# Preparing quantized weights: transposes by the DMA engines' crossbar replaced by transposes on TensorE

## The chip, the cores and the metric

One Trainium2 chip, 8 cores. Each core runs the same program on its own sequence of the batch of 8 and exchanges nothing with the others; the weights are given whole to each core. The metric is the device time of the slowest core in microseconds (us).

## The reference

```python
# x: (8, 4096, 1024); W_qkv (1024, 3072), W_o (1024, 1024); w1 (4096, 1024), w2 (1024, 4096)
x = x + layernorm(linear_attention(layernorm(x), W_qkv, W_o))     # chunked, causal, 16 heads
x = x + layernorm(ffn(layernorm(x)))

def act_quant(x):
    scale = 127.0 / clip(max(abs(x), axis=-1), EPS)
    return clip(round(x * scale), -128, 127), scale
def weight_quant(w):
    scale = 1.0 / clip(mean(abs(w)), EPS)
    return clip(round(w * scale), -1, 1), scale
def qlinear(x, w, b):
    xq, sx = act_quant(x); wq, sw = weight_quant(w)
    return einsum('bsd,hd->bsh', xq, wq) / (sx * sw) + b
def ffn(x):   # after its own layernorm with gamma, beta
    return qlinear(gelu(qlinear(h, w1, b1)), w2, b2)
```

What matters here is `weight_quant`: w1 and w2 are scaled by the mean of their absolute values and rounded to -1, 0, 1. The products contract over the second dimension of w1 and of w2, which TensorE wants on the partitions, so both weights have to be transposed too.

## The kernel before

Each core first prepares the weights, then runs four segments of eight tiles of 128 tokens. In a segment the attention of all eight tiles comes first (lines 410 to 760), then the feed-forward part of all eight.

The preparation begins with the loads of the attention weights (cast to bf16 in SBUF and written back to DRAM), the masks and the float32 identity `identf` (line 254). Then `prep_w(1)` and `prep_w(2)` run one after the other. Each has two passes over its weight:

- The mean. Eight loads of 2 MB, into two alternating halves `pw_f` and `pw_f2` of the float32 scratch, each reduced by VectorE (line 292). Two one-column matmuls sum over the partitions and spread the result; VectorE works out the scale (lines 315 to 321).
- Quantize and transpose. The weight is loaded again in tiles: w1 in 32 tiles of 128 x 1024 (512 KB), w2 in 16 tiles of 128 x 2048 (1 MB). VectorE runs `quant3` on each (lines 324, 326, 328): scale and add a large constant for rounding, subtract it, clamp and write as bf16. SyncE issues a transposing DMA for each tile, SBUF to SBUF. POOL then stores the transposed tile to DRAM with a cast to fp8, into `w1qs` or `w2qs`, from where each segment loads the whole quantized weight later.

This second pass goes by batches. For w1 a batch is eight tiles: POOL issues eight loads, VectorE quantizes four, SyncE transposes these four, POOL stores them, and the same for the other four. The next batch's loads stand in POOL's program behind the stores of the last. For w2 a batch is four tiles, quantized in one go, transposed and stored two by two.

All ordinary DMAs go through `gd_dma` (line 167), issued by POOL. It rotates over eight semaphores and waits, before reusing one, for the DMA eight calls earlier. All transposing DMAs go through `tp_dma` (line 179), issued by SyncE. With `TP_EXCLUSIVE` set, a transposing DMA waits until all ordinary ones issued so far have landed and until the transposing one before it has, and an ordinary one waits for all transposing ones before it. Each engine runs its instructions in the order in which the program issues them to it. `vo` puts a drain of VectorE between its operations. `pe_mark` and `ac_mark` let one instruction signal its end.

The lines that the change touches are in `prep_w`, from the block after `quant3` to its end. After `prep_w(2)` come the loads of the first two activation tiles (`a_load`), which POOL issues behind the last stores, the first layer norm, and the first matmuls at 695 us.

Of the kernel before, what the change touches and what calls it, by code (L numbers as in the profile page):

```python
# [9 lines left out]
BF16 = mybir.dt.bfloat16  # L10
# [17 lines left out]
def build(NT=4096, NSEG=4):  # L28
# [22 lines left out]
    SB = lambda n, sh, dt=F32: es.enter_context(nc.sbuf_tensor(n, sh, dt))  # L51
# [4 lines left out]
    bbt = SB("bbt", [128, D])  # L56
    mask4 = SB("mask4", [128, 4, 128], BF16)
    identf = SB("identf", [128, 128], F32)
    b1r = SB("b1r", [1, HID], BF16)
    b2r = SB("b2r", [1, D], BF16)  # L60
    s1rowr = SB("s1rowr", [1, 2, 128], BF16)
# [73 lines left out]
    pw_b = bv(0, 4096)  # L135
# [62 lines left out]
    def ac_mark(inst):  # L198
        cnt["ac"] += 1
        inst.then_inc(s_ac, 1)  # L200
# [39 lines left out]
    for n2 in range(2):  # L240
# [12 lines left out]
    vmemset("pilm", swc[:, 4:5], 0.75)  # L253
    vo("identf", ["iid"], lambda: V.tensor_scalar(
        out=identf[:], in0=iid[:], scalar1=0, scalar2=None, op0=ALU.is_equal))
    for j in range(4):
        vo("mask4", ["iid"], lambda j=j: V.tensor_scalar(
            out=mask4[:, j, :], in0=iid[:], scalar1=0, scalar2=None, op0=ALU.is_ge))
    vo("pil", ["pilm"], lambda: V.tensor_scalar(
        out=swc[:, 4:5], in0=swc[:, 4:5], scalar1=C52, scalar2=C52,  # L260
# [3 lines left out]
        out=mw[:], in0=swc[:, 4:5], scalar1=C52, scalar2=M32,  # L264
# [1 line left out]
    vmemset("epsm", epsv[:], EPS)  # L266
    vmemset("Ssbm", S_sb[:], 0)
    vmemset("Scrm", S_cr[:], 0)
    dv_inc()

    def prep_w(which):
        wsrc_t = (w1_h.rearrange("(a p) n -> p a n", p=128) if which == 1
                  else w2_h.rearrange("(a p) n -> p a n", p=128))
# [3 lines left out]
        wdst = w1q_h if which == 1 else w2q_h  # L277
# [5 lines left out]
        for i in range(nld):  # L283
# [4 lines left out]
            if i >= 2:  # L288
# [4 lines left out]
                out=pacc[:, i:i + 1], in_=dv,  # L293
# [4 lines left out]
            out=pacc[:, 34:35], in_=pacc[:, 0:nld], axis=AX.X, op=ALU.add))  # L298
# [17 lines left out]
            out=pacc[:, 36:37], in0=pacc[:, 35:36], scalar1=1.0 / (nt * 128 * cols),  # L316
# [3 lines left out]
            out=pacc[:, 37:38], in0=sw_s, scalar1=127.0, scalar2=None, op0=ALU.mult))  # L320
        vo("inv", ["s127"], lambda: V.reciprocal(out=inv_s, in_=pacc[:, 37:38]))
        dv_inc(); ms[f"prep_mean_{which}"] = cnt["dv"]
        def quant3(tag, fb, bb):
            vo(f"{tag}a", [], lambda b=fb: V.tensor_scalar(  # L324
                out=b, in0=b, scalar1=sw_s, scalar2=mw[:], op0=ALU.mult, op1=ALU.add))
            vo(f"{tag}b", [f"{tag}a"], lambda b=fb: V.tensor_scalar(
                out=b, in0=b, scalar1=mw[:], scalar2=None, op0=ALU.subtract))
            vo(f"{tag}c", [f"{tag}b"], lambda b=fb, o=bb: V.tensor_scalar(
                out=o, in0=b, scalar1=-1.0, scalar2=1.0, op0=ALU.max, op1=ALU.min))
        sth = {}  # L330
        if which == 1:
            fsl = ([pw_f[:, j * 1024:(j + 1) * 1024] for j in range(4)]
                   + [pw_f2[:, j * 1024:(j + 1) * 1024] for j in range(4)])
            bsl = [pw_b[:, j * 1024:(j + 1) * 1024] for j in range(4)]
            tsl = ([pw_t1[:, j * 8:(j + 1) * 8, :] for j in range(2)]
                   + [pw_t1b[:, j * 8:(j + 1) * 8, :] for j in range(2)])
            for b in range(4):
                if b == 0:
                    GP.wait_ge(s_dv, ms[f"prep_mean_{which}"])
                else:  # L340
                    GP.wait_ge(s_dv, ms[f"prep_qh_{which}_{b-1}_1"])
                hl = [gd_dma(fsl[j], wsrc_t[:, b * 8 + j, :]) for j in range(8)]
                for half in range(2):
                    for j4 in range(4):
                        j = half * 4 + j4
                        wait_gd(V, hl[j])
                        if j4 == 0 and (b > 0 or half > 0):
                            pb, ph = (b, 0) if half else (b - 1, 1)
                            V.wait_ge(s_tp, ms[f"prep_tph_{which}_{pb}_{ph}"])
                        quant3(f"q{which}_{b}_{half}_{j4}", fsl[j], bsl[j4])  # L350
                    dv_inc(); ms[f"prep_qh_{which}_{b}_{half}"] = cnt["dv"]
                    SY.wait_ge(s_dv, cnt["dv"])
                    if b > 0 or half > 0:
                        pb, ph = (b, 0) if half else (b - 1, 1)
                        for j4 in range(4):
                            wait_gd(SY, sth[(pb, ph, j4)])
                    for j4 in range(4):
                        tp_dma(tsl[j4], bsl[j4])
                    ms[f"prep_tph_{which}_{b}_{half}"] = cnt["tp"]
                    for j4 in range(4):  # L360
                        t = b * 8 + half * 4 + j4
                        sth[(b, half, j4)] = gd_dma(
                            wdst[:, :, t * 128:(t + 1) * 128], tsl[j4])
        else:
            fsl = [pw_f[:, 0:2048], pw_f[:, 2048:4096],
                   pw_f2[:, 0:2048], pw_f2[:, 2048:4096]]
            bsl = [pw_b[:, 0:2048], pw_b[:, 2048:4096],
                   pw_bh[:, 0:2048], pw_bh[:, 2048:4096]]
            tsl = [pw_t2[:, 0:16, :], pw_t2[:, 16:32, :]]
            for b in range(4):  # L370
                if b == 0:
                    GP.wait_ge(s_dv, ms[f"prep_mean_{which}"])
                else:
                    GP.wait_ge(s_dv, ms[f"prep_qh_{which}_{b-1}_0"])
                hl = []
                for j in range(4):
                    ht = b * 4 + j
                    hl.append(gd_dma(
                        fsl[j], wsrc_t[:, ht // 2, (ht % 2) * 2048:(ht % 2) * 2048 + 2048]))
                for j in range(4):  # L380
                    wait_gd(V, hl[j])
                    if j == 0:
                        if b > 0:
                            V.wait_ge(s_tp, ms[f"prep_tph_{which}_{b-1}_1"])
                        else:
                            V.wait_ge(s_tp, ms["prep_tph_1_3_1"])
                    quant3(f"q{which}_{b}_0_{j}", fsl[j], bsl[j])
                dv_inc(); ms[f"prep_qh_{which}_{b}_0"] = cnt["dv"]
                for sub in range(2):
                    SY.wait_ge(s_dv, ms[f"prep_qh_{which}_{b}_0"])  # L390
                    if b > 0 or sub > 0:
                        pb, ph = (b, 0) if sub else (b - 1, 1)
                        for j2 in range(2):
                            wait_gd(SY, sth[(pb, ph, j2)])
                    for j2 in range(2):
                        tp_dma(tsl[j2], bsl[sub * 2 + j2])
                    ms[f"prep_tph_{which}_{b}_{sub}"] = cnt["tp"]
                    for j2 in range(2):
                        ht = b * 4 + sub * 2 + j2
                        i_, hh = ht // 2, ht % 2  # L400
                        sth[(b, sub, j2)] = gd_dma(
                            wdst[:, hh * 16:(hh + 1) * 16, i_ * 128:(i_ + 1) * 128],
                            tsl[j2])
    prep_w(1)
    prep_w(2)
    ms["prep_dv"] = cnt["dv"]
# [648 lines left out]
```

## Time and profile before

| | |
|---|---|
| median of the 2 runs | 3936.82 us (3934.98 to 3938.65) |
| the profiled execution's own time | 3935.87 us |
| span of its slowest core (core 2) | 3934.3 us |
| spans of the 8 cores | 3890.5 to 3934.3 us |
| mean granted TensorE clock | 0.793 to 0.798 |
| busy on core 2 | TensorE 1981.2 us, VectorE 1527.7 us, ScalarE 644.5 us, POOL 132.7 us |
| start of the quantize pass of w1 | 157.48 us |
| start of the mean pass of w2 | 390.46 us |
| start of the quantize pass of w2 | 459.08 us |
| issue of the first activation load | 679.38 us |
| first matmul of attention | 695.32 us |

The table's last rows are times from the start of core 2's span. In the rows that follow, engines are PE (TensorE matmuls), PEld (its weight loads), DVE (VectorE), ACT (ScalarE), POOL (GpSimd) and SPq (SyncE's queue). `L324` is line 324 of the kernel. `af` is the float32 scratch, `abf` the bf16 scratch, `pb` the PSUM banks, `w` a weight in DRAM. A row's idle time is the gap on its engine ahead of it, with what ended it; "DVEq" and the like is another engine's signal. A share of DMA time above 100% comes from packets that overlap on an engine.

### The profile page before, as it was taken

How to read it: one execution, taken by the hardware profiler on the slowest of the kernel's cores; microseconds unless marked ns; L12 is line 12 of the kernel's file. 1: busy time of each engine (PE TensorE's matmuls, PEld its weight loads, DVE VectorE, ACT ScalarE, POOL GpSimd, SP SyncE). 2: the span in 40 equal slices, each digit the busy share in tenths (PEclk: the TensorE clock that was granted, in tenths of full speed). 3: DMA queues.
4: the chain of work that ended last, by engine and by line, in shares of the span. 5: the costliest groups of instructions: out<-in, count | busy, mean ns of one | idle time of the engine just before them, and what ended most of it. 6: DMA issues, size and time to landing. Idle time of an engine off the chain costs nothing.

```text
span 3934.3 us, 32760 instructions; the slowest of 8 cores (3890.5 to 3934.3 us)
## 1 busy us (share of the span) xinstructions
PE 1981.2 (50%) x10092; PEld 938.6 (24%) x10128; DVE 1527.7 (39%) x2491; ACT 644.5 (16%) x1057; POOL 132.7 (3%) x203
## 2 busy tenths in 40 slices
PE   0000000676466654764666537657566367646665
PEld 0000000443122222432222214422222144312222
DVE  0522522334544432344544413344443233454443
ACT  0000000122221211221221112212122122222111
POOL 0112011000000000000000000000000000000000
PEclk9999999767787876667888867668778676778787
DMA  9676677011311013113111131122112301131101
GB/s 201 200 136 103 225 139 117 21 31 25 102 33 36 21 46 111 26 33 94 29 33 38 30 118 25 33 77 52 27 30 38 123 22 30 25 102 32 38 19 46
DMA packets 400206, 262.21 MB, mean 67 GB/s; under 512 B 371344, under 2 KB 371360, under 8 KB 395936
## 3 DMA queue, kind: packets, MB, share of 16 engines
q0 software_dynamic: 97440, 184.58, 17.4%
q1 hardware_dynamic: 302592, 75.53, 10.4%
q8 instruction: 83, 1.36, 0.1%
q14 instruction: 91, 0.75, 0.1%
HBM read 159.41 MB, written 33.55 MB: 49 GB/s over the span
## 4 chain that ended last, share of the span: by engine, by line
PE 38%; DMA 26%; DVE 17%; ACT 9%; issue 7%; DVEq 2%; POOL 1%; SPq 0%; another core or an unknown queue 0%; ACTq 0%; POOLq 0%; PEldq 0%; PEld 0%
PE pb L955 13%; PE pb L873 13%; DMA abf<-abf 9%; DMA af<-w 5%; PE pb L477 5%; DMA af<-x 5%; DMA w2q_t<-w2qs 3%; PE pb L484 3%; PE pb L876 2%; DMA out<-x 2%; DVEq L205 1%; DMA wqkv_t<-w_qkv 1%; DVE abf L565 1%; DVE af L558 1%; ACT abf L453 1%
## 5 line engine op out<-in xcount | busy, mean ns | idle before, releaser
L873 PE MATMUL pb<-w1q_t,abf 128*128 128x512 fp8e4 x2048 | 528.8, 405 | 321.2 <-DMA abf<-abf 308.9
L955 PE MATMUL pb<-w2q_t,abf 128*128 128x512 fp8e4 x2048 | 517.5, 417 | 295.8 <-ACT s2rowr L944 262.6
L477 PE MATMUL pb<-abf,wqkv_t 128*128 128x128 bf16 x2048 | 188.5, 281 | 449.9 <-DMA abf<-abf 449.9
L955 PEld LDWEIGHTS pb<-w2q_t,abf 128*128 128x128 bf16 x2048 | 211.2, 105 | 584.6 <-issue 395.0
L888 DVE TENSOR_REDUCE khs<-af 128x1 f32<-128x1024 f32 x128 | 156.2, 1220 | 478.8 <-ACT af L884 453.5
L873 PEld LDWEIGHTS pb<-w1q_t,abf 128*128 128x128 bf16 x2048 | 188.6, 102 | 588.2 <-issue 426.9
L477 PEld LDWEIGHTS pb<-abf,wqkv_t 128*128 128x128 bf16 x2048 | 183.9, 132 | 453.7 <-issue 453.7
L301 PE MATMUL pb<-onesc,af 128*1 128x1 f32 x4 | 0.4, 163 | 443.0 <-DVEq L192 443.0
L884 ACT ACTIVATE af<-pb,scal 128x512 f32<-128x512 f32 x256 | 161.9, 683 | 274.7 <-PE pb L876 269.2
L513 DVE TENSOR_REDUCE khs<-pb 128x8 f32<-128x512 f32 x32 | 22.1, 692 | 391.4 <-ACT af L494 391.4
L324 DVE TENSOR_SCALAR af<-af,swc,mw 128x1024 f32<-128x1024 f32 (+1 forms) x48 | 47.8, 996 | 264.2 <-DMA af<-w 206.8
L292 DVE TENSOR_REDUCE af<-af 128x1 f32<-128x4096 f32 x16 | 70.7, 4420 | 159.8 <-DMA af<-w 159.8
L589 PE MATMUL pb<-abf 64*128 64x128 bf16 x256 | 19.6, 301 | 217.6 <-ACT af L712 189.3
L988 DVE RECIPROCAL scal<-scal 128x1 f32<-128x1 f32 x32 | 5.2, 164 | 318.4 <-ACT scal L984 318.4
L683 PE MATMUL pb<-wo_t,abf 128*128 128x512 bf16 x508 | 120.6, 392 | 3.5 <-DVEq L192 3.5
L968 ACT ACTIVATE af<-pb,scal 128x512 f32<-128x512 f32 x32 | 22.0, 687 | 578.6 <-PE pb L959 578.6
L502 PE MATMUL pb<-wqkv_t,abf 128*128 128x512 bf16 x512 | 115.7, 379 | 0.0
L916 DVE TENSOR_SCALAR af<-af,scal,mw 128x1024 f32<-128x1024 f32 x128 | 104.0, 813 | 24.1 <-issue 19.8
L484 PE MATMUL pb<-wqkv_t,abf 128*128 128x512 bf16 x480 | 108.8, 379 | 1.7
L301 PEld LDWEIGHTS pb<-onesc,af 128*1 128x1 f32 x4 | 0.2, 80 | 444.6 <-issue 444.6
L436 ACT ACTIVATE scal<-mv,epsv 128x1 f32<-128x1 f32 x32 | 9.4, 294 | 574.8 <-DVEq L192 574.8
L920 DVE TENSOR_SCALAR abf<-af,mw 128x1024 bf16<-128x1024 f32 x128 | 96.4, 753 | 11.0 <-issue 1.3
(155 smaller groups left out, 2514.2 us busy)
## 6 DMA issues: line engine op xcount, KB each, us to landing
af<-w POOLq DMA_DIRECT2D x16, 2048.0 KB, 9.2
wqkv_t<-qkvs POOLq DMA_DIRECT2D x3, 6144.0 KB, 24.5
af<-w POOLq DMA_DIRECT2D x32, 512.0 KB, 11.3
af<-w POOLq DMA_DIRECT2D x16, 1024.0 KB, 13.4
af<-x POOLq DMA_DIRECT2D x32, 512.0 KB, 3.6
w1q_t<-w1qs POOLq DMA_DIRECT2D x4, 4096.0 KB, 16.2
w2q_t<-w2qs POOLq DMA_DIRECT2D x4, 4096.0 KB, 27.9
out<-x POOLq DMA_DIRECT2D x32, 512.0 KB, 2.9
```

The lines of the kernel that those rows point to most:

```text
L292: vo(f"pa{i}", [], lambda i=i, dv=dstv: V.tensor_reduce(out=pacc[:, i:i + 1], in_=dv, axis=(AX.XY if per > 1 else AX.X), op=ALU.add, apply ...
L477: mi = PE.matmul(pq, lhsT=wqkv[:, kk, m * 128:(m + 1) * 128], rhs=hf[:, kk, :], start=(kk == 0), stop=(kk == 7))
L484: mi = PE.matmul(Bk[2 + n2][:, :], lhsT=hf[:, kk, :], rhs=wqkv[:, kk, 1024 + n2 * 512:1536 + n2 * 512], start=(kk == 0), stop=(kk == 7))
L502: mi = PE.matmul(Bk[vh][:, :], lhsT=hf[:, kk, :], rhs=wqkv[:, kk, 2048 + vh * 512:2560 + vh * 512], start=(kk == 0), stop=(kk == 7))
L683: mi = PE.matmul(Bk[4 + n2][:, :], lhsT=yfm[:, kk, :], rhs=wo[:, kk, n2 * 512:n2 * 512 + 512], start=(kk == 0), stop=(kk == 7))
L873: PE.matmul(Bk[bb0 + n2][:, :], lhsT=xf[:, kk, :], rhs=w1q[:, kk, hs0:hs0 + 512], start=(kk == 0), stop=False)
L876: mi = PE.matmul(Bk[bb0 + n2][:, :], lhsT=s1rowr[:, sl, :], rhs=b1r[:, hs0:hs0 + 512], start=False, stop=True)
L884: ai = A.activation(out=g_sb[:, hs0:hs0 + 512], in_=Bk[bb0 + n2][:], func=AF.Gelu, scale=scal[:, r, SL_DQ1:SL_DQ1 + 1])
L888: vo(f"qp{slab}", [], lambda slab=slab: V.tensor_reduce(out=khs[:, r, 60 + slab:61 + slab], in_=g_sb[:, slab * 1024:(slab + 1) * 1024], ax ...
L916: vo(f"y2{hh}", ["s2"], lambda hh=hh: V.tensor_scalar(out=y2, in0=g_sb[:, hh * 1024:(hh + 1) * 1024], scalar1=scal[:, r, SL_S2:SL_S2 + 1], ...
L920: vo(f"xq2{hh}", [f"y2{hh}"], lambda hh=hh: V.tensor_scalar(out=xq2_tm[:, hh * 1024:(hh + 1) * 1024], in0=y2, scalar1=mw[:], scalar2=None, ...
L955: mi = PE.matmul(Bk[4 + n2][:, :], lhsT=xq2_fm[:, kk, :], rhs=w2q[:, kk, n2 * 512:n2 * 512 + 512], start=(kk == 0), stop=False)
```

## The change

The transposing DMAs of `prep_w` are gone. A tile is quantized in place, in float32, and TensorE transposes it in blocks of 128 x 128 against `identf` into PSUM banks 5 and 6, four blocks to a bank. ScalarE copies each full bank to the bf16 tile that POOL stores: two copies for a w1 tile, four for a w2 tile. The batches are gone too: the program is written tile by tile, so that POOL's order is load, wait for ScalarE's last copy, store, and then the next tile's load. A bf16 identity `identb` is made and not used. The mean pass and all that follows the preparation are as they were.

```diff
@@ identity
     vo("identf", ["iid"], lambda: V.tensor_scalar(
         out=identf[:], in0=iid[:], scalar1=0, scalar2=None, op0=ALU.is_equal))
+    vo("identb", ["identf"], lambda: V.tensor_copy(out=identb[:], in_=identf[:]))
@@ prep_w, which == 1
-            for b in range(4):
-                if b == 0:
-                    GP.wait_ge(s_dv, ms[f"prep_mean_{which}"])
-                else:
-                    GP.wait_ge(s_dv, ms[f"prep_qh_{which}_{b-1}_1"])
-                hl = [gd_dma(fsl[j], wsrc_t[:, b * 8 + j, :]) for j in range(8)]
-                for half in range(2):
-                    for j4 in range(4):
-                        j = half * 4 + j4
-                        wait_gd(V, hl[j])
-                        if j4 == 0 and (b > 0 or half > 0):
-                            pb, ph = (b, 0) if half else (b - 1, 1)
-                            V.wait_ge(s_tp, ms[f"prep_tph_{which}_{pb}_{ph}"])
-                        quant3(f"q{which}_{b}_{half}_{j4}", fsl[j], bsl[j4])
-                    dv_inc(); ms[f"prep_qh_{which}_{b}_{half}"] = cnt["dv"]
-                    SY.wait_ge(s_dv, cnt["dv"])
-                    if b > 0 or half > 0:
-                        pb, ph = (b, 0) if half else (b - 1, 1)
-                        for j4 in range(4):
-                            wait_gd(SY, sth[(pb, ph, j4)])
-                    for j4 in range(4):
-                        tp_dma(tsl[j4], bsl[j4])
-                    ms[f"prep_tph_{which}_{b}_{half}"] = cnt["tp"]
-                    for j4 in range(4):
-                        t = b * 8 + half * 4 + j4
-                        sth[(b, half, j4)] = gd_dma(
-                            wdst[:, :, t * 128:(t + 1) * 128], tsl[j4])
+            for t in range(32):
+                s4, s8 = t % 4, t % 8
+                if t >= 8:
+                    GP.wait_ge(s_pe, ms[f"prep_pt_{which}_{t-8}"])
+                elif t == 0:
+                    GP.wait_ge(s_dv, ms[f"prep_mean_{which}"])
+                ld = gd_dma(fsl[s8], wsrc_t[:, t, :])
+                wait_gd(V, ld)
+                quant3(f"q{which}_{t}", fsl[s8], fsl[s8])
+                dv_inc(); ms[f"prep_q_{which}_{t}"] = cnt["dv"]
+                PE.wait_ge(s_dv, cnt["dv"])
+                for grp in range(2):
+                    bank = 5 + grp
+                    if t >= 1:
+                        PE.wait_ge(s_ac, ms[f"prep_ev_{which}_{t-1}_{grp}"])
+                    for q in range(4):
+                        c = grp * 4 + q
+                        mi = PE.transpose(Bk[bank][:, q * 128:(q + 1) * 128],
+                                          in_=fsl[s8][:, c * 128:(c + 1) * 128],
+                                          identity=identf[:])
+                    pe_mark(mi); ms[f"prep_pt_{which}_{t}_{grp}"] = cnt["pe"]
+                    A.wait_ge(s_pe, cnt["pe"])
+                    if grp == 0 and t >= 4:
+                        wait_gd(A, sth[t - 4])
+                    ai = A.copy(out=tsl[s4][:, grp * 4:(grp + 1) * 4, :],
+                                in_=Bk[bank][:].rearrange("p (a n) -> p a n", a=4))
+                    ac_mark(ai); ms[f"prep_ev_{which}_{t}_{grp}"] = cnt["ac"]
+                ms[f"prep_pt_{which}_{t}"] = ms[f"prep_pt_{which}_{t}_1"]
+                GP.wait_ge(s_ac, ms[f"prep_ev_{which}_{t}_1"])
+                sth[t] = gd_dma(wdst[:, :, t * 128:(t + 1) * 128], tsl[s4])
```

The branch for w2 is changed in the same way: 16 tiles `ht`, four load buffers, four groups of four transposes each over banks 5 and 6 in turn, two store buffers, and at its end

```diff
+                ms[f"prep_pt_{which}_{ht}"] = ms[f"prep_pt2_{ht}_3"]
+                GP.wait_ge(s_ac, ms[f"prep_ev_{which}_{ht}_3"])
+                sth[ht] = gd_dma(
+                    wdst[:, hh * 16:(hh + 1) * 16, i_ * 128:(i_ + 1) * 128],
+                    tsl[ht % 2])
```

## Rows read from the trace of the kernel before

**Rows 1.** Busy time by stage, core 2: the quantize passes of w1 and of w2.
```profile
core 2: us, PE busy (x) PEld busy (x) DVE busy (x) ACT busy (x) POOL busy (x), PEclk, DMA share, GB/s
...
157.48:390.46 232.98, 0.00 (x0) 0.00 (x0) 74.50 (x96) 0.00 (x0) 45.30 (x65) 1.00 0.68 125
...
459.08:679.38 220.30, 0.00 (x0) 0.00 (x0) 61.76 (x48) 0.00 (x0) 26.98 (x33) 1.00 0.70 131
```

**Rows 2.** Waits in these two stages: us in total, times, longest us.
```profile
POOL w1qs L167 <- DMA abf<-abf: 184.0, 8, 27.2
...
POOL w2qs L167 <- DMA abf<-abf: 193.2, 8, 34.3
```

**Rows 3.** Timeline around w1's first batch: start us, us, what, idle ahead of it.
```profile
196.21 0.69 DVE L328 TENSOR_SCALAR abf<-af 128x1024 bf16<-128x1024 f32 x1
...
210.62 3.46 POOL L167 DMA_DIRECT2D w1qs<-abf  x4 [19.99 <-DMA abf<-abf]
213.85 3.42 POOL L167 DMA_DIRECT2D af<-w  x6
```

**Rows 4.** POOL's issues of the stores: ns minimum, median, maximum.
```profile
L167 POOL DMA_DIRECT2D w1qs<-abf x32: 842/983/1153, 186.9 to 389.7; - x32
L167 POOL DMA_DIRECT2D w2qs<-abf x16: 1143/1158/1175, 491.9 to 678.2; - x16
```

**Rows 5.** DMA issues, 750 to 760 us: size, median us to landing.
```profile
af<-x POOLq DMA_DIRECT2D x1, 512.0 KB, 3.6
```

**Rows 6.** DMA busy tenths, 40 slices: 754.5 to 759, 186 to 198, 491 to 500.2 us.
```profile
DMA  0000000000007597569889798841000000000000
...
DMA  0000000099998999999999999940000000000000
...
DMA  0000000000009999999999999999999999950000
```

**Rows 7.** The first eight loads of w1's quantize pass.
```profile
DMA to landing us min/median/max: 5.3/9.8/12.3
```

**Rows 8.** Timeline, w2's second batch: load issue, first quantize.
```profile
511.96 2.16 POOL L167 DMA_DIRECT2D af<-w  x4
522.04 1.34 DVE L324 TENSOR_SCALAR af<-af,swc,mw 128x2048 f32<-128x2048 f32 x1 [39.80 <-DMA af<-w]
```

**Rows 9.** VectorE's float32 passes by form: busy us, mean ns.
```profile
L324 DVE TENSOR_SCALAR af<-af,swc,mw 128x1024 f32<-128x1024 f32 x32 | 26.2, 820 | 136.8 <-DMA af<-w 80.2 <-DMA abf<-abf 54.8
L326 DVE TENSOR_SCALAR af<-af,mw 128x1024 f32<-128x1024 f32 x32 | 25.3, 791 | 2.5
...
L324 DVE TENSOR_SCALAR af<-af,swc,mw 128x2048 f32<-128x2048 f32 x16 | 21.5, 1346 | 127.5 <-DMA af<-w 126.6
L326 DVE TENSOR_SCALAR af<-af,mw 128x2048 f32<-128x2048 f32 x16 | 20.6, 1286 | 1.2
```

**Rows 10.** Two lines of float32 work on TensorE: ns minimum, median, maximum.
```profile
L843 PE MATMUL pb<-identf,scal x32: 270/270/373, 1011.0 to 3835.9; 128*1 128x128 f32 x32
...
L241 PE MATMUL pb<-gb,onesr x4: 1056/1056/1187, 4.6 to 9.0; 1*128 1x512 f32 x4
```

**Rows 11.** Busy time by stretch around one transpose; granted clock third from the end.
```profile
1010.00:1012.00 2.00, 0.37 (x1) 0.08 (x1) 1.76 (x3) 0.25 (x1) 0.00 (x0) 0.50 1.15 377
```

**Rows 12.** Timeline of TensorE: that transpose, and float32 weight loads at the start.
```profile
1010.98 0.37 PE L843 MATMUL pb<-identf,scal 128*1 128x128 f32 x1 [21.39 <-DVEq L192]
...
7.28 0.33 PEld L241 LDWEIGHTS pb<-gb,onesr 1*128 1x128 f32 x1 [0.52 <-issue]
8.13 0.33 PEld L241 LDWEIGHTS pb<-gb,onesr 1*128 1x128 f32 x1 [0.52 <-issue]
```

**Rows 13.** ScalarE's copy of one PSUM bank to bf16: ns.
```profile
L489 ACT CAST abf<-pb x32: 585/585/586, 701.8 to 3412.6; 128x512 bf16<-128x512 f32 x32
```

**Rows 14.** Timeline of w2's mean pass: from VectorE's end to POOL's issue.
```profile
403.65 4.42 DVE L292 TENSOR_REDUCE af<-af 128x1 f32<-128x4096 f32 x1 [30.31 <-DMA af<-w]
408.77 0.53 POOL L167 DMA_DIRECT2D af<-w  x1 [16.82 <-DVEq L192]
```

**Rows 15.** Timeline at the start: the float32 identity.
```profile
1.99 0.23 DVE L254 TENSOR_SCALAR identf<-iid 128x128 f32<-128x128 int32 x1
```

More of the change, by code:

```diff
@@ L58, in build @@
     identf = SB("identf", [128, 128], F32)
+    identb = SB("identb", [128, 128], BF16)
     b1r = SB("b1r", [1, HID], BF16)
@@ L268, in build @@
     vmemset("Scrm", S_cr[:], 0)
-    dv_inc()
+    dv_inc(); ms["dv_identb"] = cnt["dv"]
     def prep_w(which):
@@ L333, in prep_w @@
                    + [pw_f2[:, j * 1024:(j + 1) * 1024] for j in range(4)])
-            bsl = [pw_b[:, j * 1024:(j + 1) * 1024] for j in range(4)]
             tsl = ([pw_t1[:, j * 8:(j + 1) * 8, :] for j in range(2)]
                    + [pw_t1b[:, j * 8:(j + 1) * 8, :] for j in range(2)])
-            for b in range(4):
-                if b == 0:
-                    GP.wait_ge(s_dv, ms[f"prep_mean_{which}"])
-                else:
-                    GP.wait_ge(s_dv, ms[f"prep_qh_{which}_{b-1}_1"])
-                hl = [gd_dma(fsl[j], wsrc_t[:, b * 8 + j, :]) for j in range(8)]
-                for half in range(2):
-                    for j4 in range(4):
-                        j = half * 4 + j4
-                        wait_gd(V, hl[j])
-                        if j4 == 0 and (b > 0 or half > 0):
-                            pb, ph = (b, 0) if half else (b - 1, 1)
-                            V.wait_ge(s_tp, ms[f"prep_tph_{which}_{pb}_{ph}"])
-                        quant3(f"q{which}_{b}_{half}_{j4}", fsl[j], bsl[j4])
-                    dv_inc(); ms[f"prep_qh_{which}_{b}_{half}"] = cnt["dv"]
-                    SY.wait_ge(s_dv, cnt["dv"])
-                    if b > 0 or half > 0:
-                        pb, ph = (b, 0) if half else (b - 1, 1)
-                        for j4 in range(4):
-                            wait_gd(SY, sth[(pb, ph, j4)])
-                    for j4 in range(4):
-                        tp_dma(tsl[j4], bsl[j4])
-                    ms[f"prep_tph_{which}_{b}_{half}"] = cnt["tp"]
-                    for j4 in range(4):
-                        t = b * 8 + half * 4 + j4
-                        sth[(b, half, j4)] = gd_dma(
-                            wdst[:, :, t * 128:(t + 1) * 128], tsl[j4])
@@ L366, in prep_w @@
                    pw_f2[:, 0:2048], pw_f2[:, 2048:4096]]
-            bsl = [pw_b[:, 0:2048], pw_b[:, 2048:4096],
-                   pw_bh[:, 0:2048], pw_bh[:, 2048:4096]]
             tsl = [pw_t2[:, 0:16, :], pw_t2[:, 16:32, :]]
-            for b in range(4):
-                if b == 0:
-                    GP.wait_ge(s_dv, ms[f"prep_mean_{which}"])
[L373 to L403, printed above, removed]
@@ new lines, in prep_w @@
+            for ht in range(16):
+                i_, hh = ht // 2, ht % 2
+                if ht >= 4:
+                    GP.wait_ge(s_pe, ms[f"prep_pt_{which}_{ht-4}"])
+                elif ht == 0:
+                    GP.wait_ge(s_dv, ms[f"prep_mean_{which}"])
+                ld = gd_dma(fsl[ht % 4],
+                            wsrc_t[:, i_, hh * 2048:(hh + 1) * 2048])
+                wait_gd(V, ld)
+                quant3(f"q{which}_{ht}", fsl[ht % 4], fsl[ht % 4])
+                dv_inc(); ms[f"prep_q_{which}_{ht}"] = cnt["dv"]
+                PE.wait_ge(s_dv, cnt["dv"])
+                for grp in range(4):
+                    bank = 5 + (grp % 2)
+                    pt, pg = (ht, grp - 2) if grp >= 2 else (ht - 1, grp + 2)
+                    if pt >= 0:
+                        PE.wait_ge(s_ac, ms[f"prep_ev_{which}_{pt}_{pg}"])
+                    elif grp < 2:
+                        PE.wait_ge(s_ac, ms[f"prep_ev_1_31_{grp}"])
+                    for q in range(4):
+                        c = grp * 4 + q
+                        mi = PE.transpose(Bk[bank][:, q * 128:(q + 1) * 128],
+                                          in_=fsl[ht % 4][:, c * 128:(c + 1) * 128],
+                                          identity=identf[:])
+                    pe_mark(mi); ms[f"prep_pt2_{ht}_{grp}"] = cnt["pe"]
+                    A.wait_ge(s_pe, cnt["pe"])
+                    if grp == 0 and ht >= 2:
+                        wait_gd(A, sth[ht - 2])
+                    ai = A.copy(out=tsl[ht % 2][:, grp * 4:(grp + 1) * 4, :],
+                                in_=Bk[bank][:].rearrange("p (a n) -> p a n", a=4))
+                    ac_mark(ai); ms[f"prep_ev_{which}_{ht}_{grp}"] = cnt["ac"]
+                ms[f"prep_pt_{which}_{ht}"] = ms[f"prep_pt2_{ht}_3"]
[3 more added lines that the diff above has]
+                    tsl[ht % 2])
```

## The prediction

> **What bounds the kernel now.** The change touches only the preparation of the two quantized weights, so I read the profile for that stretch. First the table by stage: between 157.48 and 390.46 us (quantize and transpose w1, 232.98 us) and between 459.08 and 679.38 us (the same for w2, 220.30 us) TensorE and ScalarE do nothing, VectorE works for 74.5 and 61.8 us, POOL for 45.3 and 27.0 us, and the DMA engines are 68 to 70% busy [rows 1]. Nothing else runs there: the first activation tile is loaded after it. So each microsecond of the 453.3 us lies on the path that sets the end, and what follows is not touched.
>
> Next the waits of these two stages: POOL waits 184.0 us for the transposes of w1 and 193.2 us for those of w2 [rows 2]. The reader is to see that a DMA transpose is what each batch is built around, one after another, with stores and loads shut out meanwhile. Last the timeline of one batch [rows 3]. VectorE is through with the batch at 196.9 us and its eight load buffers are free, yet the loads of the next batch go out at 213.85 us, right behind the four stores issued from 210.62 us: POOL's queue keeps program order, and what waits in it holds back all that is written behind it. This is the row on which the forecast hangs.
>
> Per tile, the stages now take 232.98/32 = 7.28 us for w1 and 220.30/16 = 13.77 us for w2. The change has to beat these two numbers.
>
> **The change, part by part.** *The order of POOL's queue.* Before, POOL issued eight (w2: four) loads, then the stores. After, it is: load t, wait for ScalarE's last copy of tile t (`prep_ev`), store t, load t+1. The added wait has the next load queued behind it. That load waits in truth only for a buffer that was freed eight (four) tiles ago, but it can't pass. VectorE waits for the load, TensorE for VectorE, ScalarE for TensorE, POOL for ScalarE: nothing of two tiles overlaps but the store of one with the load of the next. The time of a tile is therefore the sum of a chain, from store issue to store issue. The waits added on TensorE and ScalarE have nothing else queued behind them.
>
> *Store issue.* 0.98 us for w1, 1.16 us for w2, medians of POOL's rows [rows 4].
>
> *Load, from issue to landing.* An isolated 512 KB load lands 3.6 us after its issue [rows 5], of which its packets fill some 16 of 40 slices of 0.1125 us, 1.75 us; they begin about 1.2 us after the issue. The store stands ahead in the same queue. Four w1 stores keep the DMA engines busy in 18 slices of 0.3 us, 5.4 us, so one takes 1.35 us; two w2 stores 23 slices of 0.23 us, 5.3 us, so one takes 2.65 us [rows 6]. A w1 store starts about 1.4 us after its issue and so ends at 2.75 us, where the load's own packets could start at 0.98 + 1.2 = 2.2 us: it adds 0.6 us, which gives 4.2 us. From above: the first of eight loads with nothing ahead took 5.3 us [rows 7]. Neither row is a single load behind a small store; I take 4.5 us, nearer to the isolated one, since here too one load is outstanding. For w2, the first of four 1 MB loads landed 522.04 - 511.96 = 10.1 us after issue behind two stores [rows 8]; with one store less ahead that is 10.1 - 2.65 = 7.4 us. Its bounds are 10.1 us, and 3.6 + 1.75 = 5.35 us, which is an isolated load of twice the bytes with no store in its way.
>
> The Trainium skill, "DMA: Bandwidth & Descriptors", section "Anatomy of one DMA", fits a load as about 2.0 us plus bytes over 436 GB/s. For 512 KB that is 3.2 us where the row has 3.6 us, and for 1 MB 4.4 us; with it in place of the isolated rows the estimate of the sum would be some 28 us less. I go by the rows. Its section "Rules for kernel authors" also advises to issue a load early and wait late, so that the fixed part is hidden; the new order does the opposite, and pays that part 48 times.
>
> *VectorE.* Three passes, the third now also written as float32. 0.82 + 0.79 + 0.79 us for 1024 columns and 1.35 + 1.29 + 1.29 us for 2048 [rows 9], with two gaps of 0.08 us: 2.55 and 4.09 us, the wake-up by the load 0.1 us on top.
>
> *TensorE.* 8 float32 transposes for a w1 tile, 16 for a w2 tile, 512 in all; before has none with 128 data columns. The nearest row is the transpose of the scale at L843, with the same moving operand: 270 ns median and 373 ns at most; one of 0.37 us comes after 21.4 us of idle in a stretch with granted clock 0.50, the 1.2 GHz level [rows 10 to 12]. The difference of 103 ns for 128 columns between the levels means two array cycles a column: 107 ns at 2.4 GHz, 213 ns at 1.2 GHz. One float32 weight load of 128 columns takes 0.33 us, but the loads at L241 start 0.85 us apart, the pace of the matmul passes, so loads hide behind matmuls [rows 12]. As TensorE idles between its bursts (some 2 in 12 us), I take the lower level, though the stage's row shows 1.00 while TensorE does nothing: 0.33 + 8 x 0.213 + 0.16 = 2.2 us and 0.33 + 16 x 0.213 + 0.16 = 3.9 us. Low end: 2.4 GHz, 1.25 and 2.1 us. High end: nothing hidden, 8 x (0.33 + 0.373) = 5.6 us and 11.2 us. Two PSUM banks alternate and ScalarE's copy of the first group lies beside TensorE's second.
>
> The Trainium skill, "TensorE: Matmul & The Clock Gate", section "Part 4: PE-mode transpose", gives 275 to 390 ns for a 128 x 128 bf16 transpose. Taken one after another, estimated from the 390 ns, a tile would cost 3.1 and 6.2 us and the sum be 66 us more; no row of before shows such a transpose.
>
> *ScalarE and the way back.* Only the last copy counts: 0.59 us like L489's copy of a 128x512 bank [rows 13]. From TensorE to it 0.1 us, from VectorE to TensorE 0.15 us. From an engine's end to POOL's DMA issue 0.7 us: the reduction ends at 403.65 + 4.42 = 408.07, POOL issues at 408.77 [rows 14].
>
> *Sum of a w1 tile:* 0.98 + 4.5 + 0.1 + 2.55 + 0.15 + 2.2 + 0.1 + 0.59 + 0.7 = 11.87 us, x 32 = 380 us against 233: +147.
> *Sum of a w2 tile:* 1.16 + 7.4 + 0.1 + 4.09 + 0.15 + 3.9 + 0.1 + 0.59 + 0.7 = 18.19 us, x 16 = 291 us against 220: +71.
> *Edges:* the first load of w2's mean and the first x load now have one store ahead of them and not four or two: 2.65 us less for x and, of three w1 stores of 1.35 us, perhaps 3 us less: -6 together. The added copy `identb` is used nowhere; like the making of `identf` (0.23 us at 2 us into the run [rows 15]) it lies where VectorE has nothing to wait for but the first weight's load: nothing.
> Total +212 us on the profiled execution's own 3935.87 us, which is 0.95 us under the median of the runs: 4148 us.
>
> **The rivals.** *Dearer transposes.* If a float32 transpose goes through the array in two passes, as the plain float32 matmuls of L241 do (four recorded for two written [rows 10]), TensorE takes 0.33 + 8 x 0.427 = 3.75 and 7.2 us: +1.55 x 32 + 3.3 x 16 = +102, 4250 us. With no weight load hidden, 5.6 and 11.2 us: +226, 4374 us. For it: no such load was seen at full 128 rows. Against it: L843 is recorded once per call.
>
> *A shorter chain.* Loads land like isolated ones (3.6 and 5.35 us): -0.9 x 32 - 2.05 x 16 = -62, 4086 us. If TensorE also gets the 2.4 GHz level, -30 - 29 more: 4027 us. For it: a single load meets little other traffic. Against it: the stores' packets are issued first to the same queue.
>
> *Faster than before.* The loads don't wait behind POOL's new wait. Then tiles overlap and the DMA engines bound the pace: 1.75 + 1.35 = 3.1 us x 32 = 99 us and 3.5 + 2.65 = 6.15 us x 16 = 98 us, with a filling of 12 and 18 us: 227 us for 453, 3704 us. It decides once a tile takes under 7.3 us (w1) and 13.8 us (w2). For it: what is removed, 48 exclusive transposes, is truly the bound now. Against it: the loads of [rows 3], ready and held behind stores in the same queue. Even the cheapest value of each term gives 10.0 and 14.3 us a tile.
>
> **How the numbers follow.** The forecast's mechanism and prices (4110 to 4200 us) 60%, dearer transposes (up to 4374) 20%, the shorter chain (4015 to 4110) 13%, loads that run ahead 3%, anything within 2% of before 4%. All lowest terms together give +91 us (4027), all highest +506 us (4442); neither is likely as a whole. I give 4060 to 4260 us. About 2%, 79 us, is what a measurement tells here: faster 3%, same 4%, slower 93%.
>
> **What would show it.** In the changed kernel's profile: a stage of some 380 us for w1 and 291 us for w2, no transposes by DMA before the first activation tile, POOL waiting for ScalarE and not for transposes, and VectorE waiting once a tile for a load of some 4.5 and 7.4 us. A load issued before the store of the tile ahead would refute the chain. Eight transposes that take far from 2.2 us mean a wrong price for TensorE; stages later than the preparation that differ by over 1% mean something that I haven't seen.

## The result and the profile after

The changed kernel takes 4161.55 us (median of 11 runs, 4131.19 to 4236.52) where the kernel before takes 3935.03 us (median of 10 runs): a ratio of 1.0566, 95% interval 1.0532 to 1.06. The longest of the 11 runs, 4236.52 us, fell into a slower state that the chip has whatever the kernel, and the ratio leaves it out. The forecast was 4148 us. The profiled execution took 4162.64 us, its slowest core, core 7, spans 4161.1 us.

Busy time by stage on core 7 of the changed kernel, with the columns of [rows 1]: the quantize pass of w1, the mean pass of w2, the quantize pass of w2, the stretch to the first matmul of attention, and all the rest. The boundaries are those of the table of before: POOL's first load of the pass, and the issue of the first activation load.

```profile
155.33:531.75 376.42, 62.09 (x256) 50.21 (x256) 72.26 (x96) 37.53 (x64) 45.08 (x64) 1.00 0.34 56
531.75:597.87 66.12, 0.74 (x4) 0.61 (x4) 36.16 (x13) 0.31 (x2) 4.25 (x9) 1.00 0.73 256
597.87:892.75 294.88, 60.90 (x256) 48.34 (x256) 61.74 (x48) 37.45 (x64) 27.17 (x32) 0.62 0.38 70
892.75:907.20 14.45, 0.04 (x1) 0.08 (x2) 1.97 (x5) 1.53 (x2) 1.06 (x3) 0.53 0.61 109
907.20:4161.10 3253.90, 1994.08 (x10112) 945.97 (x10112) 1313.91 (x2303) 639.28 (x1046) 42.57 (x76) 0.74 0.18 47
```

The first row stands against 232.98 us before, the third against 220.30 us [rows 1]: +143.4 and +74.6 us, 218 us together. VectorE had about the same to do (72.3 and 61.7 us, for 74.5 and 61.8 us before). The transposes were put on an idle engine and the stage has become emptier: the DMA engines' share fell from about 0.7 to 0.34 and 0.38, and no compute engine is busy for more than about a fifth of either stage. That is the signature of a chain without overlap, not of a slow engine.

The timeline of one w1 tile on core 7, from its store issue to the next one (start us, us, what, idle ahead of it):

```profile
165.06 0.86 POOL L168 DMA_DIRECT2D w1qs<-abf  x1 [9.19 <-ACT abf L362]
165.84 0.63 POOL L168 DMA_DIRECT2D af<-w  x1
170.67 0.81 DVE L326 TENSOR_SCALAR af<-af,swc,mw 128x1024 f32<-128x1024 f32 x1 [9.08 <-DMA af<-w]
171.56 0.75 DVE L328 TENSOR_SCALAR af<-af,mw 128x1024 f32<-128x1024 f32 x1
172.39 0.69 DVE L330 TENSOR_SCALAR af<-af 128x1024 f32<-128x1024 f32 x1
173.33 1.57 PEld L355 LDWEIGHTS pb<-identf,af 128*128 128x128 f32 x8 [10.03 <-issue]
173.37 1.94 PE L355 MATMUL pb<-identf,af 128*128 128x128 f32 x8 [9.65 <-DVEq L193]
174.54 0.59 ACT L362 CAST abf<-pb 128x512 bf16<-128x512 f32 x1 [10.15 <-PE pb L355]
175.40 0.59 ACT L362 CAST abf<-pb 128x512 bf16<-128x512 f32 x1 [0.27 <-PE pb L355]
176.65 0.86 POOL L168 DMA_DIRECT2D w1qs<-abf  x1 [10.18 <-ACT abf L362]
```

Read the starts downwards: ScalarE's first copy lies beside TensorE's second group, the weight loads (PEld) beside the transposes, and the store's transfer beside the next load; all else begins after what stands above it has ended or landed, and each engine is idle for 9 to 10 us between two tiles. Against [rows 3], where loads go out one behind the other without a wait, one load is issued here, 0.78 us after the store's issue, and the next one 11.6 us later.

The waits of the same core, between 155 and 532 us and between 598 and 893 us (us in total, times, longest us). POOL now waits for ScalarE's copy where it waited for transposing DMAs [rows 2]:

```profile
POOL w1qs L168 <- ACT abf L362: 298.5, 29, 10.9
DVE af L326 <- DMA af<-w: 295.5, 32, 10.4
...
POOL w2qs L168 <- ACT abf L400: 233.5, 14, 17.3
...
DVE af L326 <- DMA af<-w: 224.4, 16, 15.1
```

### The profile page after: what moved, and what is told of

Its sections match the earlier page's. It is cut to its first block, busy times and chain, and to the rows that moved or that the text cites. A ratio compares the mean times of both kernels' runs of the same rounds, so it can differ in the third digit from the quotient of the medians.

```text
span 4161.1 us, 33823 instructions; the slowest of 8 cores (4105.9 to 4161.1 us)
## 1 busy us (share of the span) xinstructions
PE 2125.8 (51%) x10640; PEld 1048.3 (25%) x10640; DVE 1525.1 (37%) x2492; ACT 719.8 (17%) x1185; POOL 132.2 (3%) x203
## 4 chain that ended last, share of the span: by engine, by line
PE 39%; DMA 24%; DVE 18%; ACT 9%; issue 8%; DVEq 1%; another core or an unknown queue 0%; SPq 0%; ACTq 0%; POOLq 0%; POOL 0%; PEldq 0%; PEld 0%
PE pb L959 13%; PE pb L877 12%; DMA af<-w 9%; DMA abf<-abf 5%; PE pb L481 5%; DMA af<-x 4%; PE pb L488 3%; DMA w2q_t<-w2qs 3%; PE pb L880 2%; PE pb L355 2%; DMA out<-x 1%; PE pb L393 1%; DVE af L326 1%; DVE af L328 1%; DMA wqkv_t<-w_qkv 1%
## 5 line engine op out<-in xcount | busy, mean ns | idle before, releaser
L481 PE MATMUL pb<-abf,wqkv_t 128*128 128x128 bf16 x2048 | 197.7, 289 | 230.4 <-DMA abf<-abf 230.4
L481 PEld LDWEIGHTS pb<-abf,wqkv_t 128*128 128x128 bf16 x2048 | 193.1, 136 | 234.6 <-issue 234.6
L355 PE MATMUL pb<-identf,af 128*128 128x128 f32 x256 | 62.1, 424 | 314.1 <-DVEq L193 314.1
L393 PE MATMUL pb<-identf,af 128*128 128x128 f32 x256 | 60.9, 417 | 233.1 <-DVEq L193 232.8
L355 PEld LDWEIGHTS pb<-identf,af 128*128 128x128 f32 x256 | 50.2, 224 | 325.7 <-issue 325.7
L393 PEld LDWEIGHTS pb<-identf,af 128*128 128x128 f32 x256 | 48.3, 219 | 245.4 <-issue 243.9
```

Source lines behind the costliest of these rows:

```text
L355: mi = PE.transpose(Bk[bank][:, q * 128:(q + 1) * 128], in_=fsl[s8][:, c * 128:(c + 1) * 128], identity=identf[:])
L393: mi = PE.transpose(Bk[bank][:, q * 128:(q + 1) * 128], in_=fsl[ht % 4][:, c * 128:(c + 1) * 128], identity=identf[:])
L481: mi = PE.matmul(pq, lhsT=wqkv[:, kk, m * 128:(m + 1) * 128], rhs=hf[:, kk, :], start=(kk == 0), stop=(kk == 7))
```

## The experiments

All times are compared with the kernel before, run on the same chip beside them. The first four experiments ran on one chip (kernel before: 3933.36 us) and the last four on another (3941.80 us), so where two versions from different groups are compared, the difference of their medians is uncertain by some 10 us; their ratios and their stages are the better guide. Stages are those of the slowest core of each profile. The diffs show the branch for w1, with `...` where lines are left out; the branch for w2 is changed in the same way. `K1` (w1) and `K2` (w2) are the numbers of tiles whose loads are issued at the start.

**The old batches with the new transposes.** The order of POOL's queue goes back to eight (four) loads ahead of a batch's stores; the transposes stay on TensorE. `K1` is 8 and `K2` is 4.

```diff
-                ld = gd_dma(fsl[s8], wsrc_t[:, t, :])
-                wait_gd(V, ld)
+                if t == 0:
...
+                    for u in range(K1):
+                        lds[u] = gd_dma(fsl[u % 8], wsrc_t[:, u, :])
+                wait_gd(V, lds[t])
...
                 sth[t] = gd_dma(wdst[:, :, t * 128:(t + 1) * 128], tsl[s4])
+                if t % 8 == 7 and t < 31:
+                    for u in range(t + 1, t + 9):
+                        lds[u] = gd_dma(fsl[u % 8], wsrc_t[:, u, :])
```

> The changed kernel's TensorE transposes, but with the loads issued in batches as the old kernel did: all eight loads of a w1 batch (four for w2) ahead of that batch's stores. Chain theory (the loss comes from the order of POOL's queue, not from TensorE's transposes): a w1 batch takes 5.3 us to the first landing, 8 x 2.57 us of VectorE, 3.5 us for the last tile's way through TensorE and ScalarE and 0.9 us of store issue, 30 us, so the w1 stage about 121 us; a w2 batch 7.4 + 4 x 4.1 + 5.4 + 1.2 = 30 us, the stage about 121 us; together 242 us for the 671 us of the changed kernel and the 453 us of the kernel before: about 3730 us in all. Rival (TensorE's transposes with their copies are what is slow): they stay as they are, at least 2.8 us a w1 tile and 5.5 us a w2 tile on top of a batch's VectorE time, about 3830 us or more.

Measured: 3736.53 us, ratio 0.9501 (0.9486 to 0.9516). The stages of core 2, w1 and w2:

```profile
156.38:289.17 132.79, 62.09 (x256) 50.20 (x256) 78.19 (x96) 37.53 (x64) 45.24 (x64) 1.00 0.86 157
354.74:482.85 128.11, 49.53 (x256) 39.40 (x256) 64.89 (x48) 36.10 (x64) 27.40 (x33) 0.72 0.85 162
```

So with the loads in the old batches the kernel is 197 us faster than the one before. That is what taking out the transposing DMAs is worth together with what went with them, the waits that kept loads and stores out while one ran, and the stores that waited for a whole group; these shares were not separated. The same 512 transposes cost 425 us more with the loads issued one by one: the loss is the order's. Each stage is 7 to 12 us above the 121 us expected. One batch of w1 begins like this in the timeline of core 2:

```profile
189.10 4.39 POOL L168 DMA_DIRECT2D af<-w  x8
195.43 0.81 DVE L326 TENSOR_SCALAR af<-af,swc,mw 128x1024 f32<-128x1024 f32 x1 [10.67 <-DMA af<-w]
```

The first load lands 6.3 us after its issue and not 5.3 us; once a batch that makes 4 of the 12 us by which w1 is above. VectorE makes another 6 us: it is busy for 78.19 us in this stage where the serial order had 72.26 us (see the last section).

**Loads that run ahead.** Eight (four) loads at the start, then the load of tile t+8 (t+4) behind the store of tile t. `K1` is 8 and `K2` is 4.

```diff
                 sth[t] = gd_dma(wdst[:, :, t * 128:(t + 1) * 128], tsl[s4])
+                if t + K1 < 32:
+                    u = t + K1
+                    if u >= 8 and K1 < 8:
+                        GP.wait_ge(s_pe, ms[f"prep_pt_{which}_{u-8}"])
+                    lds[u] = gd_dma(fsl[u % 8], wsrc_t[:, u, :])
```

> The changed kernel with its loads running ahead: eight w1 loads (four w2 loads) at the start, then the load of tile t+8 (t+4) behind the store of tile t. Chain theory: nothing of the chain is left but the slowest station. DMA engines need 1.75 + 1.35 = 3.1 us for a w1 tile and 3.5 + 2.65 = 6.15 us for a w2 tile, VectorE 2.5 and 4.1 us, TensorE 1.9 and 3.9 us. Stages of about 111 and 117 us, 3718 us in all. Rival (a single load is slow because it is small, whatever stands around it, or stores and loads hinder each other): stages of over 200 us each, above 3890 us.

Measured: 3683.92 us, ratio 0.9376 (0.9356 to 0.9396): faster than both kernels. The stages of core 0, and waits in them:

```profile
156.72:257.53 100.81, 62.05 (x256) 50.16 (x256) 80.21 (x96) 37.45 (x64) 47.81 (x65) 1.00 1.18 207
324.59:425.68 101.09, 57.38 (x256) 45.98 (x256) 66.58 (x48) 35.97 (x64) 36.68 (x33) 0.68 1.13 205
```
```profile
DVE af L326 <- DMA af<-w: 9.6, 19, 5.8
...
ACT abf L405 <- DMA w2qs<-abf: 34.6, 13, 4.6
...
DVE af L326 <- DMA af<-w: 25.1, 12, 7.5
```

201.9 us for the two stages, 228 us expected. In w1, VectorE waits 9.6 us in all for loads and is busy for 80 of 101 us; its tiles start 2.86 us apart. It sets the pace, and not the DMA engines, for which the expectation had 3.1 us a tile: that price was too high. In w2 ScalarE waits for the stores to leave its buffers and VectorE for loads.

**Two tiles under way.** The same edit with `K1` and `K2` at 2, so that two loads go out at the start and the load of tile t+2 follows the store of tile t.

```diff
-        sth = {}
+        sth, lds, K1, K2 = {}, {}, 2, 2
```

> The changed kernel with two loads at the start and the load of tile t+2 behind the store of tile t, so that two tiles are under way and not one. Chain theory: a tile's chain of 11.6 us (w1) and 18.6 us (w2) is shared by two, 5.8 and 9.3 us a tile, stages of about 192 and 158 us, about 3840 us in all. Rival (a station is saturated): the pace hardly changes, over 4000 us.

Measured: 3832.22 us, ratio 0.9734 (0.9706 to 0.9762). Core 5:

```profile
158.70:351.04 192.34, 62.07 (x256) 50.18 (x256) 72.29 (x96) 37.52 (x64) 44.93 (x64) 1.00 0.63 109
419.31:576.16 156.85, 56.72 (x256) 44.41 (x256) 61.74 (x48) 37.02 (x64) 27.92 (x32) 0.64 0.71 132
```

192 and 157 us, as the halved chain has it (192 and 158 us). With the load of a tile issued one, two and eight tiles ahead the w1 stage takes 376, 192 and 101 us: the number of tiles under way is the cause, and it acts in proportion until a station saturates. Eight tiles ahead doesn't mean eight transfers at once: the median load lands 5.5 us after its issue there, about two of VectorE's 2.86 us steps, and the other buffers hold tiles that have landed.

**Load before store.** One pair swapped, still behind the wait for ScalarE. `K1` and `K2` are 1.

```diff
                 GP.wait_ge(s_ac, ms[f"prep_ev_{which}_{t}_1"])
+                if t + K1 < 32:
+                    u = t + K1
...
+                    lds[u] = gd_dma(fsl[u % 8], wsrc_t[:, u, :])
                 sth[t] = gd_dma(wdst[:, :, t * 128:(t + 1) * 128], tsl[s4])
```

> The changed kernel with one pair swapped: behind ScalarE's last copy POOL issues the next tile's load first and then the store. If the store's packets delay the load as the prediction has it, the load lands like an isolated one (3.7 us for w1, 5.35 us for w2) and the store's issue leaves the chain: 9.8 us a w1 tile for 11.6, 14.8 us a w2 tile for 18.6, about -118 us, 4043 us. If the store's packets cost the load nothing, only the issue of the store leaves the chain, 0.8 x 32 + 1.16 x 16 = -44 us, 4117 us.

Measured: 4062.52 us, ratio 1.032 (1.0297 to 1.0344), and 99 us less than the changed kernel; the stages of core 1 take 327.01 and 245.06 us, 49 and 50 us less. DMA issues with median us to landing, first of the changed kernel, then of this one:

```profile
af<-w POOLq DMA_DIRECT2D x32, 512.0 KB, 4.9
...
af<-w POOLq DMA_DIRECT2D x16, 1024.0 KB, 7.7
```
```profile
af<-w POOLq DMA_DIRECT2D x32, 512.0 KB, 4.0
...
af<-w POOLq DMA_DIRECT2D x16, 1024.0 KB, 5.6
```

The store ahead in the queue costs a load 0.9 us for w1 and 2.1 us for w2, the rest of the gain is the issue that leaves the chain: (0.9 + 0.8) x 32 + (2.1 + 1.16) x 16 = 107 us, near the 99 us seen. The price that the prediction put on the store's packets (0.6 and 2.1 us) is confirmed in kind, and for w2 in size. Whether the load waits for the store's packets or for the queue's work on the store before them, these runs don't tell apart.

**Each transpose twice**, in the serial order and with the loads ahead.

```diff
-                    for q in range(4):
+                    for q in (0, 1, 2, 3, 0, 1, 2, 3):
```

> The changed kernel with each transpose done twice (the second into the same place): 16 for a w1 tile, 32 for a w2 tile. Chain theory: TensorE's time lies on the chain at the pace of 1.2 GHz, 0.217 us a transpose, so 0.217 x (8 x 32 + 16 x 16) = +111 us, about 4270 us. If the longer bursts lift the granted clock, the added ones cost half, +55 us. Rival (TensorE is hidden behind the load or the store): no change, 4160 us.

Measured: 4251.21 us, ratio 1.0782 (1.0762 to 1.0802), 90 us more than the changed kernel; its two stages are 83 us longer.

> Each transpose twice, as in the run before, in the kernel whose loads run ahead (3684 us with single transposes; a w1 tile takes 3.15 us and a w2 tile 6.3 us there). Chain theory: there TensorE's time counts only where it becomes the slowest station: 16 transposes take about 3.7 + 0.3 us and 32 about 7.1 + 0.4 us at 1.2 GHz, so +0.85 x 32 + 1.2 x 16 = +46 us, well under the +111 us of the serial order, about 3730 us; at 2.4 GHz nothing. If TensorE counts in full in any order: 3795 us.

Measured: 3699.92 us, ratio 0.9387 (0.9369 to 0.9406). The median is 16 us above that with single transposes, but the two ran on different chips: their ratios, 0.9387 and 0.9376, agree within the intervals, and the two stages together take 205.0 us for 201.9 us. In the serial order 256 more transposes a stage made the stages 83 us longer. TensorE lies on the chain in the one and is all but hidden in the other, as the chain theory has it. Both costs are below what was expected. Stages w1 and w2 of the serial one (core 4) and of the one with loads ahead (core 0):

```profile
159.75:588.82 429.07, 115.76 (x512) 104.38 (x512) 72.31 (x96) 37.44 (x64) 45.08 (x65) 0.56 0.29 49
657.82:983.13 325.31, 97.03 (x512) 93.69 (x512) 61.74 (x48) 37.44 (x64) 27.16 (x32) 0.59 0.35 64
```
```profile
159.08:259.64 100.56, 63.54 (x512) 57.04 (x512) 79.76 (x96) 37.45 (x64) 48.82 (x64) 1.00 1.19 208
327.95:432.39 104.44, 65.47 (x512) 59.46 (x512) 66.05 (x48) 36.19 (x64) 36.86 (x32) 0.91 1.14 199
```

The w1 stage of the serial one grew by 52.7 us, where 0.217 x 256 = 55.6 us was expected. The w2 stage grew by 30.4 us only: TensorE's busy time rose by 36.1 us (97.03 for 60.90 us), as some of its transposes took 272 ns and not 421 ns, and the loads' median was 0.4 us shorter, 7.3 us for 7.7 us. With loads ahead 512 transposes kept TensorE busy hardly longer than 256 had (63.5 for 62.1 us in w1, 65.5 for 57.4 us in w2). The reason is the clock, in the last section.

**bf16 transposes**, in the serial order and with the loads ahead. VectorE's third pass writes the bf16 buffers of the old kernel, and a plain matmul with `identb` does the transpose. Before it writes a bf16 buffer again, VectorE also waits for TensorE to be through with the tile four before.

```diff
-                quant3(f"q{which}_{t}", fsl[s8], fsl[s8])
+                if t >= 4:
+                    V.wait_ge(s_pe, ms[f"prep_pt_{which}_{t-4}"])
+                quant3(f"q{which}_{t}", fsl[s8], bsl[t % 4])
...
-                        mi = PE.transpose(Bk[bank][:, q * 128:(q + 1) * 128],
-                                          in_=fsl[s8][:, c * 128:(c + 1) * 128],
-                                          identity=identf[:])
+                        mi = PE.matmul(Bk[bank][:, q * 128:(q + 1) * 128],
+                                       lhsT=bsl[t % 4][:, c * 128:(c + 1) * 128],
+                                       rhs=identb[:], start=True, stop=True,
+                                       skip_group_check=True)
```

> The changed kernel with the third pass of VectorE writing bf16 and TensorE multiplying the bf16 tile with the bf16 identity. The prediction's price for float32 was two array cycles a column. If that holds, bf16 takes one: 0.107 us less a transpose, 0.107 x 512 = 55 us, and about 0.1 us less of the last one's latency a tile: about -60 us, 4101 us. Rival (a transpose's pace is set by its weight load or a fixed cost that doesn't depend on the type): no change, 4160 us.

Measured: 4122.38 us, ratio 1.0459 (1.0437 to 1.0482), 39 us less than the changed kernel; its two stages are 34 us shorter. One tile's burst on core 2, to be set against the 1.94 us above:

```profile
308.32 1.01 PE L359 MATMUL pb<-identb,abf 128*128 128x128 bf16 x8 [10.08 <-DVEq L193]
309.05 1.07 ACT L367 CAST abf<-pb 128x512 bf16<-128x512 f32 x2 [10.02 <-PE pb L359]
310.79 0.86 POOL L168 DMA_DIRECT2D w1qs<-abf  x1 [9.69 <-ACT abf L367]
```

Eight transposes cost 0.93 us less, 0.116 us each, near the 0.107 us that the price of float32 had given; the run changes the type and the instruction (a plain matmul for a transpose) together and can't tell which of the two it is. But ScalarE's two copies now stand back to back behind TensorE, so that from the burst's start to the end of the last copy it takes 1.80 us for 2.62 us, 0.82 us less. The w1 stage shrank by 17.9 us, 0.56 us a tile; the loads' median, 5.0 us for 4.9 us, takes 0.1 us of the difference, and about 0.16 us a tile stays open. The w2 stage shrank by 16.4 us, 1.03 us a tile. What the expectation had left out is ScalarE: with bf16 its copies, some 0.54 us each, keep the pace and not TensorE.

> bf16 transposes in the kernel whose loads run ahead. Chain theory: TensorE isn't the slowest station there, VectorE (w1) and the DMA engines (w2) are, so nothing changes: 3684 us within 10 us. If TensorE set the pace, up to 60 us less.

Measured: 3689.26 us, ratio 0.9359 (0.9344 to 0.9375), the same as with float32 and loads ahead (0.9376) within the intervals. With eight (four) tiles overlapping, the cost of a transpose no longer matters.

## Why the prediction was right

**The cause** was named as the chain through POOL's queue, and the experiments isolate it: the same transposes with loads in batches, two ahead, or eight ahead give 3737, 3832 and 3684 us. The prediction hung its forecast on a row of the old kernel, loads whose buffers were free and that went out behind stores [rows 3]. That row is weaker than the prediction has it: with `TP_EXCLUSIVE` each of those loads waited for the same transposing DMAs as the stores did, so it would hardly have gone out sooner from another place in the queue. The changed kernel issues no transposing DMA in the preparation, its loads carry no such wait, and they still come one per tile, right behind the store (165.84 and 177.42 us on core 7). That, and the runs with the loads moved, show the order at work.

**The stages:** w1 380 us forecast, 376.4 measured; w2 291 forecast, 294.9 measured. Term by term, for a w1 tile of 11.76 us (376.42/32) and a w2 tile of 18.43 us (294.88/16), where the forecast had 11.87 and 18.19 us (the measured terms of w1 add up to 11.67 us, since the tile read below is a little shorter than the mean one):

| term | forecast w1, w2 | measured w1, w2 |
|---|---|---|
| store issue, to the load's issue | 0.98, 1.16 | 0.78, 1.16 |
| load, issue to landing (median) | 4.5, 7.4 | 4.9, 7.7 |
| three passes of VectorE | 2.55, 4.09 | 2.41, 4.02 |
| VectorE to TensorE | 0.15 | 0.29, 0.27 |
| transposes | 2.2, 3.9 | 1.94, 3.90 |
| wake-ups by the load and of ScalarE | 0.2 | 0.1, 0.1 |
| last copy | 0.59 | 0.59 |
| ScalarE to POOL | 0.7 | 0.66, 0.67 |

The measured values beside the medians are read from the tile above and from this w2 tile on the same core:

```profile
761.61 1.18 POOL L168 DMA_DIRECT2D w2qs<-abf  x1 [16.78 <-ACT abf L400]
762.77 0.54 POOL L168 DMA_DIRECT2D af<-w  x1
770.74 1.35 DVE L326 TENSOR_SCALAR af<-af,swc,mw 128x2048 f32<-128x2048 f32 x1 [14.67 <-DMA af<-w]
...
773.53 1.23 DVE L330 TENSOR_SCALAR af<-af 128x2048 f32<-128x2048 f32 x1
...
775.03 3.90 PE L393 MATMUL pb<-identf,af 128*128 128x128 f32 x16 [14.78 <-DVEq L193]
...
779.03 0.59 ACT L400 CAST abf<-pb 128x512 bf16<-128x512 f32 x1 [0.27 <-PE pb L393]
780.29 1.17 POOL L168 DMA_DIRECT2D w2qs<-abf  x1 [16.98 <-ACT abf L400]
```

The load was under-sized by 0.4 and 0.3 us: for w1 the store ahead costs 0.9 us and not 0.6 us (the swapped pair), and a load with no store ahead and one issued right behind it 4.0 us, where the isolated one took 3.6 us. The Trainium skill's fit ("DMA: Bandwidth & Descriptors", "Anatomy of one DMA", 3.2 us for 512 KB) is further off from these 4.0 us than the row of an isolated load was. Its advice in "Rules for kernel authors" to issue early and wait late is what the version with loads ahead does. VectorE's pass that writes float32 again was over-priced: 0.69 and 1.23 us, the same as with bf16. So the sums came nearer than their terms. For w1, the load and the step from VectorE to TensorE were together 0.54 us too low and the others together 0.74 us too high, and w1's stage is 3.4 us below the forecast while w2's is 3.8 us above it: that the two together hit 671 us is in part luck. One bound is off by a slip: for 2.4 GHz the prediction gives a tile's transposes 1.25 and 2.1 us, where its own formula gives 0.33 + 8 x 0.107 + 0.16 = 1.35 us and 2.2 us. It bears on the low end only; all 256 transposes of w1 took 417 to 448 ns, the lower level that the forecast assumed.

**The edges** gave 2.5 us (66.12 for 68.62 us) and 1.5 us (14.45 for 15.94 us), 4 us and not 6.

**The rest** of the kernel was taken as unchanged. From the issue of the first activation load to the end the slowest cores took 3254.9 us before and 3268.4 us after, 13 us more; in the eight experiments, whose code from there on is the same, this stretch took 3234 to 3267 us. Over all eight cores of the two profiles it took 3218 to 3258 us before and 3228 to 3268 us after. So the surplus of 13 us, the largest part of the forecast's miss, is 0.4% of the stretch and lies at the upper end of what the stretch does anyway; whether the change has a part in it stays open. The shortest spans of a core, 3890.5 us before and 4105.9 us after, are 215.4 us apart, close to the +212 us of the sum. Why some cores take some 40 us longer than others in that stretch was not looked into.

**The rivals.** Dearer transposes: no, the bursts took 1.94 and 3.90 us, one pass and weight loads hidden. The shorter chain: no, the loads were longer than the isolated ones, 4.9 and 7.7 us for 3.6 and 5.35 us. Loads that run ahead: not in this kernel, as POOL's program order forbids it; put in by hand, it gave 3684 us where that rival's arithmetic had 3704 us.

## What to carry to other kernels

When an operation moves to an idle engine, write down the order of every queue around it and ask what the next load has to wait for. A load that stands behind a wait for this tile's last step turns a pipeline into a chain, and then every latency counts once a tile, 48 times here; the price of the moved operation itself hardly matters (bf16 or float32, once or twice) once enough tiles overlap, which was tried with eight and four, not with two. The number of tiles under way is the first thing to vary: one, two and eight gave 376, 192 and 101 us.

## What the runs showed of the hardware

**Transposes can have TensorE at its higher clock.** Duration in ns (minimum, median, maximum) of the weight loads and transposes of the changed kernel's w1 pass, and of the kernel with each transpose twice and loads ahead:

```profile
L355 PEld LDWEIGHTS pb<-identf,af x256: 180/230/231, 161.7 to 528.9; 128*128 128x128 f32 x128
L355 PE MATMUL pb<-identf,af x256: 417/421/448, 161.8 to 529.1; 128*128 128x128 f32 x128
```
```profile
L354 PEld LDWEIGHTS pb<-identf,af x512: 137/141/230, 166.9 to 257.2; 128*128 128x128 f32 x171
L354 PE MATMUL pb<-identf,af x512: 272/273/445, 166.9 to 257.3; 128*128 128x128 f32 x171
```

One burst of the second, from its timeline, holds 16 transposes in the 1.94 us that eight take in the first:

```profile
201.06 1.94 PE L354 MATMUL pb<-identf,af 128*128 128x128 f32 x16 [0.81 <-ACT abf L361]
```

In the changed kernel, TensorE works 1.94 us and then idles for 9.65 us; in the other it is busy for 63.5 of 100.6 us, and the median transpose takes 273 ns, as the ones at L843 inside the feed-forward part do [rows 10]. In its w2 stage the granted clock reads 0.91, against 0.62 in that of the changed kernel. So doubling the transposes added only 1.5 us to TensorE's busy time in w1 and 8.1 us in w2. The Trainium skill, "TensorE: Matmul & The Clock Gate", section "Part 4: PE-mode transpose", says of the higher clock that it "doesn't engage" for transposes; this run, in which TensorE did nothing but float32 transposes in the w1 stage, shows otherwise. The column for the granted clock reads 1.00 in both w1 stages, though the durations in one are those of the lower level and in the other mostly those of the higher one: until the first recorded change of a trace it is no guide, and durations are.

**Some passes of VectorE take longer while POOL issues a DMA.** The second pass over 1024 columns takes 0.75 us in the serial order. In the version with loads ahead, on core 0, it takes longer when POOL issues a DMA meanwhile:

```profile
202.05 0.87 POOL L168 DMA_DIRECT2D w1qs<-abf  x1 [1.39 <-ACT abf L361]
202.39 1.05 DVE L328 TENSOR_SCALAR af<-af,mw 128x1024 f32<-128x1024 f32 x1
```

Over a w1 stage that is 80.2 us of VectorE for 72.3 us. Of the 32 second passes there, 30 overlap with an issue of POOL and take 1.00 us in the mean, and the two that don't take 0.75 us. But an overlap alone is not enough: 28 of the 32 first passes overlap with one too, and all 32 take 0.81 or 0.82 us. The coincidence is what the traces show; that the one causes the other wasn't tested by itself.
